# A selective-scan kernel: the product with B made on TensorE by diagonal matrices, most products with C made on GpSimd

### What is the reference?

```python
def _mamba(x, in_w, conv_w, conv_b, xproj_w, dt_w, dt_b, Alog, Dp, out_w):
    xi, z = jnp.split(x @ in_w.T, 2, axis=-1)
    ...                                     # causal convolution of 4 taps: xc
    u = silu(xc + conv_b)
    x_dbl = u @ xproj_w.T
    dt, Bm, Cm = x_dbl[..., :16], x_dbl[..., 16:32], x_dbl[..., 32:]
    delta = jax.nn.softplus(dt @ dt_w.T + dt_b)
    A = -jnp.exp(Alog)
    dA = jnp.exp(jnp.einsum('bld,dn->bldn', delta, A))
    dBu = jnp.einsum('bld,bln,bld->bldn', delta, Bm, u)
    # over l:  h = dA[l] * h + dBu[l];  y[l] = einsum('bdn,bn->bd', h, Cm[l])
    ...
    return (y + u * Dp) * silu(z) @ out_w.T
```

### Which lines change?

TensorE makes the product with B_n. `delta * u` is turned by TensorE to have tokens on the partitions (`xT`); a DMA writes the rows of B to the diagonals of matrices in DRAM that were zeroed once, and other DMAs load these matrices (`Bd`). For each state, eight matmuls of 128 columns give `delta * u * B_n` in PSUM, in one of two buffers, three states ahead; in a unit that continues a chunk, four one-column matmuls add the state carried in. The decays go to three buffers in SBUF. The scan reads the decay from SBUF and the product from PSUM, and writes one of eight SBUF buffers. GpSimd multiplies 13 of 16 states by rows of C that a DMA spreads; VectorE does states 5, 8 and 15, with the row of C spread in float32. One step of softplus (`soft_one`) goes from ScalarE to VectorE. Positions of several interleaved pieces move.

```diff
-        hb = [area(at + NDI * MC * n, NDI, MC) for n in range(DS)]
-        hc = [area(at + NDI * MC * i, NDI, MC) for i in range(RC)]
+        Bd = area(32 * KB, DS, MT, P)
+        hall = area(48 * KB, HB, NDI, MC)
+        hb = [hall[:, i] for i in range(HB)]
+        dk = [area((80 + 4 * i) * KB, NDI, MC) for i in range(ND)]
+        xT = [area((92 + 4 * i) * KB, MT, DI) for i in range(2)]
...
+            VEC_STATES = (5, 8, 15)
+            POOL_STATES = [n for n in range(DS) if n not in VEC_STATES]
+            LEAD, LATE_SUM = 3, 4
...
-                        sp.dma_start(bc_scr[g % 2, :, :], xd[g % 2][DTR:DTR + 2 * DS, :]).then_inc(bc_out, 16)
+                        sp.dma_start(diagonals(g % 2), xd[g % 2][B0:B0 + DS, :].rearrange("n (i t) -> n i t", i=MT),
+                                     allow_slow_non_contiguous=True).then_inc(diag_out, 16)
+                        sp.dma_start(c_scr[g % 2], xd[g % 2][C0:C0 + DS, :]).then_inc(c_out, 16)
...
                     def scan(m):
...
-                        h = in_time(d, flat(b))
-                        V.tensor_tensor_scan(h, in_time(d, flat(decay(m))), h, 0.0,
-                                             ALU.mult, ALU.add).then_inc(scanned, 1)
+                        slot_free(m - HB)
+                        dve.wait_ge(dbu, m + 1)
                         dve.wait_ge(dA_done, NDI * (m + 1))
+                        V.tensor_tensor_scan(in_time(d, flat(b)), in_time(d, flat(dk[m % ND])),
+                                             in_time(d, flat(from_b(m))), 0.0, ALU.mult, ALU.add).then_inc(scanned, 1)
...
+                    def turned(g, i):
...
+                        for e in range(NDI):
+                            mm = nc.tensor.transpose(bank(7)[:, e * P:(e + 1) * P],
+                                                     du[g % 2][:, e, i * P:(i + 1) * P], ident[:])
+                        mm.then_inc(xt_mm, 1)
+
+                    def times_b(m):
+
+                        g, n = m // DS, m % DS
+                        d, o = UNITS[g][0], from_b(m)
+                        if n == 0:
+                            pe.wait_ge(xt_ev, MT * (g + 1))
+                        if n % NB == 0:
+                            pe.wait_ge(diag_in[n // NB], 16 * (g + 1))
+                        if m >= 2:
+                            pe.wait_ge(scanned, m - 1)
+                        if g % NMC:
+                            pe.wait_ge(inj_h, 2 * carries(g) + n // (DS // 2) + 1)
+                        for e in range(NDI):
+                            for i in range(MT):
+                                takes = g % NMC != 0 and i == first(d) // P
+                                mm = nc.tensor.matmul(o[:, e, i * P:(i + 1) * P], xT[g % 2][:, i, e * P:(e + 1) * P],
+                                                      Bd[:, n, i, :], start=True, stop=not takes)
+                                if takes:
+                                    mm = nc.tensor.matmul(o[:, e, first(d):first(d) + 1], ident[:],
+                                                          inj[g % 2][:, n, e:e + 1], start=False, stop=True)
+                        mm.then_inc(dbu, 1)
...
+                    def pooled_sum(m):
+
+                        g, n = m // DS, m % DS
+                        pe.wait_ge(pw, PTH[m] + 1)
+                        if g and n == 0:
                             pe.wait_ge(gated, g)
+                        add_state(hb[m % HB], n == 0, n == DS - 2).then_inc(psig, 1)
...
                     for g in range(NU):
                         for n in range(DS):
                             m = g * DS + n
+                            if m + LEAD < DS * NU:
+                                times_b(m + LEAD)
                             if m in NTH:
-                                if NTH[m] + 1 < len(VEC):
-                                    weights(VEC[NTH[m] + 1])
                                 state_sum(m)
+                            if m - LATE_SUM in PTH:
+                                pooled_sum(m - LATE_SUM)
...
-                                nc.scalar.activation(decay(m)[:, e, rest(d)], dl[g % 2][:, e, rest(d)], ACT.Exp,
+                                nc.scalar.activation(dk[m % ND][:, e, rest(d)], dl[g % 2][:, e, rest(d)], ACT.Exp,
                                                      scale=Aneg[:, d, e, n:n + 1]).then_inc(dA_done, 1)
...
+                    def weigh(m):
+
+                        j = m // NB
+                        pool.wait_ge(scanned, m + 1)
+                        pool.wait_ge(c_in[j % 2], 16 * (j // 2 + 1))
+                        nc.gpsimd.tensor_tensor(hb[m % HB], hb[m % HB], col(Cb[j % 2][:, m % NB, :])
+                                                .broadcast_to([P, NDI, MC]), ALU.mult).then_inc(pw, 1)
...
-                            nc.gpsimd.tensor_tensor(hb[n], du[g % 2], col(Bb[j % 2][:, n % NB, :])
-                                                    .broadcast_to([P, NDI, MC]), ALU.mult).then_inc(dbu, 1)
```

More of the change, by code:

```diff
@@ L167, in build @@
         sz = [area((24 + 4 * i) * KB, NDI, MC) for i in range(2)]
-        at = 32 * KB
-        hb = [area(at + NDI * MC * n, NDI, MC) for n in range(DS)]
-        hall = area(at, DS, NDI, MC)
-        at += DS * NDI * MC
-        hc = [area(at + NDI * MC * i, NDI, MC) for i in range(RC)]
+        Bd = area(32 * KB, DS, MT, P)
[3 more added lines that the diff above has]
+        xT = [area((92 + 4 * i) * KB, MT, DI) for i in range(2)]
+        hc = [area((104 + 4 * i) * KB, NDI, MC) for i in range(RC)]
         at = 113 * KB
@@ L175, in build @@
         at += 2 * DS * NDI
[L176 to L179, removed]
+        kept_h = area(at, DS, NDI)
+        shift = area(at + DS * NDI, NT // NCH)
         tt, tl = [area((120 + 4 * i) * KB, NDI, MC) for i in range(2)]
@@ L183, in build @@
         at += 2 * MC
-        Bb = [area(at + NB * MC * i, NB, MC) for i in range(2)]
+        Cb = [area(at + NB * MC * i, NB, MC) for i in range(2)]
         WfT = area(0, KC, HF)
@@ L195, in build, with diagonals @@
         sel_scr = nc.dram_tensor("sel_scr", (PARTS * NE, NE // 2, P), BF16, kind="Internal").ap()
-        bc_scr = nc.dram_tensor("bc_scr", (2, 2 * DS, MC), F32, kind="Internal").ap()
+        c_scr = nc.dram_tensor("c_scr", (2, DS, MC), F32, kind="Internal").ap()
+        diag_scr = nc.dram_tensor("diag_scr", (2, P, DS * MT * P), F32, kind="Internal").ap()
+        def diagonals(i):
+            row = DS * MT * P
+            return bass.AP(diag_scr.tensor, i * P * row, [[MT * P, DS], [P, MT], [row + 1, P]])
         x_out = ctx.enter_context(nc.semaphore("x_out"))
@@ L244, in build @@
                     (gatec, "gate")]
-            SPREAD = [(xpT[:, :, :, at:at + n], a["xpT"][:, :, :, src:src + n])
-                      for at, src, n in ((0, 0, XP), (XC[1], XC[0], DS), (XC[2], XC[0], DS))]
-            NLOAD = 16 * (len(LOADS) + len(ROWS) + len(SPREAD) * 2)
+            NLOAD = 16 * (len(LOADS) + len(ROWS))
             @block.sync
@@ L256, in _ @@
                 sp.wait_ge(blank, 1)
-                for dst, src in SPREAD:
-                    for d in range(2):
-                        sp.dma_start(dst[:, d], src[:, d]).then_inc(loaded, 16)
+                for i in range(2):
+                    sp.dma_start(diag_scr[i], zero).then_inc(spilt, 16)
                 sp.wait_ge(loaded, NLOAD)
@@ L795, in build @@
             NU = len(UNITS)
-            POOL_STATES = list(range(DS))[POOLED]
+            VEC_STATES = (5, 8, 15)
+            POOL_STATES = [n for n in range(DS) if n not in VEC_STATES]
+            NPOOL, NVEC = len(POOL_STATES), len(VEC_STATES)
             NG4 = DS // NB
-            VEC = [m for m in range(DS * NU) if m < DS or m % DS not in POOL_STATES]
+            VEC = [m for m in range(DS * NU) if m % DS in VEC_STATES]
             NTH = {m: w for w, m in enumerate(VEC)}
-            POOL_SUM = {7: 0, 9: 1, 11: 2}
-            FINISH = 2
+            PTH = {m: w for w, m in enumerate(m for m in range(DS * NU) if m not in NTH)}
+            LEAD, LATE_SUM = 3, 4
+            FINISH = 4
             def pooled(g):
@@ L834, in pe_piece @@
                     return (XE,) + XE_PE[n]
+                e = n - x_first(g)
+                if 0 <= e < NDI and g + 2 < NU:
+                    return X, g + 2, e
                 if n in PRE_PE:
@@ L950, in in_time, with from_b, keeps @@
                     return ap if d == 0 else ap[:, ::-1]
-                def decay(m):
+                def from_b(m):
                     return bank(2 + 2 * (m % 2), 2).rearrange("p (e t) -> p e t", t=MC)
+                def keeps(g):
+                    return DS // 2 * len([i for i in range(g) if (i + 1) % NMC])
                 def flat(ap):
@@ L991, in _, with c_batch, diag_batch @@
                     sp.wait_ge(wdn_in, 16)
-                    def rows_loaded(batches):
-                        for j, b in enumerate(bc_b):
```

(188 more changed lines are left out.)

191 lines of the change are left out of this document (57 added, 134 removed).

### Where does the old version spend its time?

The page is one execution under the profiler, slowest core; times in us unless marked ns, Lnnn a source line. Parts: engine busy times, 40 slices in busy tenths (PEclk is TensorE's granted clock), DMA queues, the critical chain, the costliest instruction groups (busy, mean ns, idle before and its releaser), DMA issues. The chain is left out here.

```text
span 7165.8 us, 59936 instructions
## 1 busy us (share of the span) xinstructions
PE 5750.5 (80%) x18532; PEld 3309.9 (46%) x18532; DVE 5422.6 (76%) x6112; ACT 3527.9 (49%) x6962; POOL 4487.6 (63%) x2668
## 2 busy tenths in 40 slices
PE   5778788887888877878778887798877988778887
PEld 4444364443544435544355443554435544454444
DVE  5579954899648995489854998549986499765996
ACT  1177611775127751277512774137741377413773
POOL 3179841897419974199641996419954299543994
PEclk8899998999999998999989999899998999989999
DMA  2011110111101111011110111101111011110111
GB/s 87 17 36 43 39 47 17 40 44 39 43 22 38 43 49 37 15 41 43 46 37 15 41 43 46 43 9 43 43 46 43 12 42 44 41 43 13 46 43 41
DMA packets 238126, 271.70 MB, mean 38 GB/s; under 512 B 144906, under 2 KB 194994, under 8 KB 231860
## 3 DMA queue, kind: packets, MB, share of 16 engines
q1 hardware_dynamic: 237748, 267.25, 11.6%
HBM read 246.13 MB, written 21.07 MB: 37 GB/s over the span
## 5 line engine op out<-in xcount | busy, mean ns | idle before, releaser
L1204 DVE TENSOR_TENSOR_SCAN wk<-ps,wk 128x1024 f32<-128x1024 f32 x1024 | 2317.2, 2276 | 161.3 <-ACT ps L1716 128.8
L1866 POOL TENSOR_TENSOR wk<-wk 128x1024 f32<-128x1024 f32 x1024 | 2381.6, 2359 | 8.1
L1403 PE MATMUL ps<-wk,ident 128*128 128x512 f32 x4096 | 2059.8, 631 | 24.2 <-DVE wk L1224 24.2
L1716 ACT ACTIVATE ps<-wk,Aneg 128x255 f32<-128x255 f32 x4096 | 1702.1, 461 | 596.1 <-DVE wk L1204 583.9
L440 POOL TENSOR_SCALAR rstd<-mv 128x4 f32<-128x4 f32 x146 | 38.1, 261 | 1974.1 <-DVE mv L433 1974.1
L1403 PEld LDWEIGHTS ps<-wk,ident 128*128 128x128 f32 x4096 | 752.4, 201 | 668.2 <-issue 628.0
L1214 DVE TENSOR_TENSOR wk<-wk,ps 128x1024 f32<-128x1024 f32 x856 | 1022.0, 1194 | 11.2 <-DVE wk L1204 5.7
L1398 PE MATMUL ps<-wk,sel 112*128 112x256 bf16 x856 | 245.5, 287 | 622.3 <-DVE wk L1214 608.8
L546 POOL TENSOR_TENSOR wk<-wk 128x4096 f32<-128x4096 f32 x64 | 529.6, 8281 | 295.0 <-ACT wk L668 295.0
L1346 PE MATMUL ps<-xnp,inT 128*128 128x256 f32 (+1 forms) x2048 | 572.1, 406 | 88.5 <-ACT wk L1568 62.8
L1346 PEld LDWEIGHTS ps<-xnp,inT 128*128 128x128 f32 x2048 | 407.8, 203 | 347.1 <-issue 126.0
(11 more groups left out here) (198 smaller groups left out, 8006.5 us busy)
## 6 DMA issues: line engine op xcount, KB each, us to landing
wk<-bc_scr SPq DMA_DIRECT2D x256, 512.0 KB, 3.6
wk<-bc_scr SPq DMA_DIRECT2D x56, 384.0 KB, 3.5
wk<-in_wgT SPq DMA_DIRECT2D x8, 1536.0 KB, 6.6
wk<-in_wuT SPq DMA_DIRECT2D x8, 1536.0 KB, 9.6
wk<-in_wdn SPq DMA_DIRECT2D x8, 1536.0 KB, 6.5
wk<-in_x SPq DMA_DIRECT2D x18, 512.0 KB, 4.0
o_scr<-wk SPq DMA_DIRECT2D x64, 128.0 KB, 3.0
wk<-o_scr SPq DMA_DIRECT2D x32, 256.0 KB, 3.6
```

Source lines behind the costliest of these rows:

```text
L1204: V.tensor_tensor_scan(h, in_time(d, flat(decay(m))), h, 0.0, ALU.mult, ALU.add).then_inc(scanned, 1)
L1403: mm = nc.tensor.matmul(bank(j), ident[:], h[:, 2 * j:2 * j + 2, :] .rearrange("p e t -> p (e t)"), start=first, stop=last)
L1716: nc.scalar.activation(decay(m)[:, e, rest(d)], dl[g % 2][:, e, rest(d)], ACT.Exp, scale=Aneg[:, d, e, n:n + 1]).then_inc(dA_done, 1)
L1866: nc.gpsimd.tensor_tensor(hb[n], du[g % 2], col(Bb[j % 2][:, n % NB, :]) .broadcast_to([P, NDI, MC]), ALU.mult).then_inc(dbu, 1)
```

### How long did it take before?

| quantity | value |
|---|---|
| device time, median of 3 runs | 7168.3 us (7167.15 to 7169.64) |
| the profiled execution, first to last instruction | 7165.8 us |
| TensorE busy with matmuls | 5750.5 us (80%) |
| VectorE busy | 5422.6 us (76%) |
| GpSimd busy | 4487.6 us (63%) |
| ScalarE busy | 3527.9 us (49%) |
| mean granted clock of TensorE | 0.919 of full speed |

### What happened to the run time?

Change in run time: +21.4%.

The changed kernel takes 8699.6 us (8697.5 to 8701.1) against 7168.4 us before: 1.2135 times as long, 95% interval 1.2118 to 1.2152, or 1531 us more.

A forecast was written before the change was run, and what follows sets the result against it. TensorE was to bound the state loop: 3.1 us less 0.2 plus 3.2, about 6.1 us per state against 3.7; 2.4 us times 1024 is about 2480 us more, giving 9650 us, range 8900 to 10300.

The forecast's parts named there:

- So I take 0.145 us: 3.2 us per state.: TensorE in the state loop: 22 added records per state on average, 0.145 us each, adding 3.2 us per state.
- 32 records of the router in 4.67 us: Router stretch on TensorE: 32 records with new 128x128 weights and 16 columns, read as 0.146 us each.
- 256 columns at 0.24 us: TensorE before the change: a record with 256 columns was taken to cost 0.24 us.
- 3.7 us for each state: Steady stretch of the state loop before: one state taken as about 3.7 us, for 1024 states in all.
- 3.1 less 0.2: TensorE's old work per state: 38/45 of 3.7 is 3.1 us already, and 0.2 us of weighing goes.
- The low end of the range: TensorE in the state loop: 0.11 us per record instead of 0.145 us, the 8900 us end.
- Two records for a float32 product: TensorE in the state loop: 195 sum-line records in 49 states are four per state for two products.
- The relief of VectorE and GpSimd: State loop: VectorE about 0.75 us per state less, near 3.0; GpSimd near 2.7 us per state.
- The strongest way to the other side: TensorE's new records fit its idle 0.6 us per state, near 0.03 us each; near 7100 us; faster given 0.04.
- The diagonals' four-byte writes: DMA writes of B to the diagonals: taken to hide behind a unit.

### Why was the prediction wrong in size and right in direction?

Forecast were 9650 us (8900 to 10300) and a bound by TensorE; measured were 8699.6 us. Direction and mechanism held; the sum was some 950 us too long, and the time fell 200 us below the range.

- **The main cause of the measured outcome is TensorE's 22 added records per state**, 16 for the eight float32 products with the diagonals and, on average, 6 for the carry. Added alone to the old kernel, on a zero operand that nobody waits for, they took it from 7171 us to 8689.7 us, against 8699.6 us for the whole change. Taking 4 of the 8 carry records out of the changed kernel gave 311 us back (8388.6 us), and making the products in bfloat16, one record each, 891 us (7809.0 us).
- **The step that failed: "So I take 0.145 us: 3.2 us per state."** A record takes 0.112 us at the full clock, where the changed kernel's state loop runs throughout: six records from 1623.37 to 1624.04 us. So 22 records are 2.46 us, and the error is 0.73 us per state, or about 740 us over 1024 states. The row used for it, 32 records of the router in 4.67 us, was read as one rate, but the granted clock fell within it: 1.00 in the first half, 0.57 in the second, 1.2 GHz for most of that. After the change the same 32 records took 3.74 us, all at 2.4 GHz. The other row used, 256 columns at 0.24 us, was busy time, which holds the tail of the last record of each run; the starts of those records lie 0.216 us apart. The Trainium skill ("TensorE: Matmul & The Clock Gate", section "LDWEIGHTS (loading the stationary operand)") gives a weight load as its columns divided by 1.2 in ns, an estimate of 107 ns for 128. The float32 loads here agree to about 5%: they start 112 ns apart for records of 1, 16 and 128 columns. The bfloat16 loads do not: with the products in bfloat16, loads of 128 columns in a row start 58 ns apart, and the measurement decides.
- **The other 200 us or so: the kernel before was taken as even.** The forecast put 3.7 us for each state, about 60 us for a unit, read from a steady stretch, and raised all alike. But the units of before take 3.85 us per state on average, about 160 us more over 1024 states: the first took 67.1 us and the seventh 70.6 us. These two grew by -0.7 and 19.4 us and the last by 17.4 us, where the second to fourth grew by 32 to 33 us. TensorE had had more room in them: in the second sequence it was idle for 15.5, 19.9 and 21.6 us in the first, seventh and eighth unit, and for about 9 us in each of the others. The state after the change is where the sum puts it once the record is right: 3.1 less 0.2 and plus 2.46 is 5.36 us, and 5.30 us were measured on average.
- **The low end of the range** allowed for 0.11 us per record and so had the record right; that the time came out below 8900 us comes mostly from the uneven kernel before.
- **Two records for a float32 product** was right. A bfloat16 product is one record and takes 0.057 us; a float32 product is two and takes 0.22 us, about four times as long. The Trainium skill ("FP8 and Floating Point Precision", section "TensorE Precision Notes") speaks of four passes through the array for true float32; the ratio of about four agrees.
- **The relief of VectorE and GpSimd** was sized well. With most of the products and sums left out of TensorE, VectorE was busy 39.0 of 45 us in units of some 56 us, about 3.0 us per state as forecast; GpSimd's 33 to 35 of 45 are 2.6 to 2.7 us. In the changed kernel that relief is idle time: VectorE sat 81 us ahead of 49 scans. At TensorE's price it is worth nothing: the old kernel with TensorE's new records added, where VectorE and GpSimd keep all their old work, takes as long as the change (8689.7 against 8699.6 us).
- **The strongest way to the other side** needed 0.03 us per record; at 0.112 us it was never near.
- **The diagonals' four-byte writes** did hide: packets under 512 bytes rose from 144,906 to 408,154, yet neither TensorE's products nor the scans show idle time that a DMA ended.

What stays open: below about 80 us per unit the rate of records no longer tells the whole time. With bfloat16 products the time fell by 891 us where TensorE was spared about 1365 us; it was then idle for 2.2 of 45 us and partly at the lower clock, but what each of the two cost wasn't taken apart. Nor was it shown whether the moved products would gain if TensorE's part were cheap.

### What carries over to other kernels?

Before work goes to an engine that is not the bottleneck, add up what it still has free in that very stage: here TensorE had some 0.6 us per state free and was given 2.5 us. Count records, not matmuls, and up to 128 columns not columns either: a float32 matmul is two records, each with its own weight load, and one of a single column costs nearly as much as one of 128 (0.10 us per record by the carries taken out, against 0.112 us), so carries and other thin matmuls are best merged. When a rate is taken from a stretch of the trace, look at the granted clock inside it first; cutting the stretch in two is enough.

### What did the runs show that was not expected?

Float32 records of 1, 16 and 128 columns with weights of their own have their weight loads 0.112 us apart, so a thin matmul saves next to nothing; records of 256 columns follow at 0.216 us. The granted clock was not the same in all stretches: the old state loop, with TensorE busy about 38 of 45 us, showed 0.96 and 1.00 in neighbouring stretches of 45 us, and the changed one, with 45 of 45, 1.00 in all that were looked at in its middle. With most of the products with B and of the sums left out, TensorE was busy 36 to 38 of 45 us and the clock was at 0.83 and 0.86. What made it fall was not tried. The router's records followed at 0.112 us at the full level and at 0.214 us at the lower one, so a stretch at the lower level gives back part of what TensorE is spared.
